# First layer's routing: the inverse deviation on ScalarE, GpSimd left with the scatters, the zero fill ahead of later x, and router logits in four column strips

### What does this kernel compute?

```python
x = x + 0.5 * ffn(layernorm(x), w_router, w_gate, w_up, w_down)
x = x + attn(layernorm(x), W_proj, A, Bp, D, W_delta, b_delta)
x = x + 0.5 * ffn(layernorm(x), w_router, w_gate, w_up, w_down)

def ffn(x, ...):                       # xt: 16384 x 256
    logits = xt @ w_router             # 32 experts
    probs = softmax(logits); top1 = argmax(probs); gate = probs[top1]
    pos = cumsum(onehot(top1), axis=0)[token, top1] - 1
    slot = where(pos < C, top1 * C + pos, dropped)
    buf[slot] = xt                     # E x C x H
    y = (silu(buf @ w_gate) * (buf @ w_up)) @ w_down
    return xt + where(accepted, y[slot] * gate, 0)
```

### What does the change do?

`Tail` gets new pieces, and `route` uses them. In `route` the moments' two small results come from VectorE, the power -1/2 is Exp(-0.5 Ln(.)) on ScalarE, with one table set loaded at the start, and the factors nb, s1 and s2 are made on VectorE. GpSimd does nothing but wait for the fill and scatter. The factors are held for three batches instead of two. In SyncE's queue the 16 fills come after the first batch's x, with one quarter of the second batch's x behind every four fills, and the third batch's x behind them all.

In both routing tails the logits are formed for four tiles (a pair p of units) at a time: the router weights are the stationary operand, each tile's product goes to its own 32 partitions of one PSUM bank, ScalarE copies the 128 x 128 result to SBUF, and one transpose puts it in the logits' bank. In `attention` the raw logits share the bank `BC` with the counts and with `sums`, with waits for it, and the steps of the selection move by one. The hunks that only replace `t % 2` by `t % XR`, count steps, or declare counters are left out.

```diff
-            def __init__(self, stack, tag, turn_banks, logit_banks, count_bank, groups, stream, slots):
-                self.bt, self.bl, self.bc = turn_banks, logit_banks, count_bank
+            def __init__(self, stack, tag, turn_banks, logit_banks, count_bank, raw_bank, groups, stream, slots):
...
                 self.bs = s([P, 2, gt, 6])
                 self.mv = s([P, 2, gt, 2])
-                self.rb, self.nb, self.ve, self.mn = (s([P, 2, TB]) for _ in range(4))
-                self.s1, self.s2 = s([P, 2, TB]), s([P, 2, TB])
+                self.rb, self.nb, self.ve, self.mn = (s([P, XR, TB]) for _ in range(4))
+                self.s1, self.s2 = s([P, XR, TB]), s([P, XR, TB])
                 self.xn = s([P, XR, TB, RW], F32, "xn")
-                self.xt = s([P, 2, HC, CH, P])
+                self.xt = s([P, 2, HC, 2 * CH, P])
...
 
+            def dve_moments(self, dve, g):
+                lo, hi = self.groups[g]
+                r, n = lo // NC % XR, CH * (hi - lo)
+                k = slice(CH * lo % TB, CH * lo % TB + n)
+                dve.wait_ge(self.stats_in.sem, self.stats_in.at(hi))
+                apart(dve)
+                for i in range(n):
+                    ins = dve.bn_aggr(self.mv[:, g % 2, i, :], self.bs[:, g % 2, i, :])
+                ins.then_inc(self.aggregated.sem, 1)
+                dve.wait_ge(self.aggregated.sem, self.aggregated.at(g + 1))
+                dve.tensor_scalar(self.mn[:, r, k], self.mv[:, g % 2, 0:n, 0], -1.0, None, ALU.mult)
+                dve.tensor_scalar(self.ve[:, r, k], self.mv[:, g % 2, 0:n, 1], EPS, None,
+                                  ALU.add).then_inc(self.stats.sem, 1)
+
+            def act_rstd(self, act, g):
+                lo, hi = self.groups[g]
+                t, r, n = lo // NC, lo // NC % XR, CH * (hi - lo)
+                k = slice(CH * lo % TB, CH * lo % TB + n)
+                if lo % NC == 0:
+                    act.wait_ge(self.ready.sem, self.ready.at(t - 2))
+                act.wait_ge(self.stats.sem, self.stats.at(g + 1))
+                apart(act)
+                act.activation(self.ln[:, 0:n], self.ve[:, r, k], ACT.Ln).then_inc(self.logged.sem, 1)
+                act.wait_ge(self.logged.sem, self.logged.at(g + 1))
+                act.activation(self.rb[:, r, k], self.ln[:, 0:n], ACT.Exp, scale=-0.5).then_inc(self.powered.sem, 1)
+
+            def dve_factors(self, dve, g):
+                lo, hi = self.groups[g]
+                t, r, n = lo // NC, lo // NC % XR, CH * (hi - lo)
+                k = slice(CH * lo % TB, CH * lo % TB + n)
+                if lo % NC == 0:
+                    dve.wait_ge(self.normed.sem, self.normed.at(NC * (t - 2)))
+                    dve.wait_ge(self.based.sem, self.based.at(NC * (t - 2)))
+                dve.wait_ge(self.powered.sem, self.powered.at(g + 1))
+                apart(dve)
+                dve.tensor_tensor(self.nb[:, r, k], self.mn[:, r, k], self.rb[:, r, k],
+                                  ALU.mult).then_inc(self.rdone.sem, 1)
+                dve.tensor_scalar(self.s1[:, r, k], self.rb[:, r, k], 0.5, 1.0, ALU.mult, ALU.add)
+                dve.wait_ge(self.rdone.sem, self.rdone.at(g + 1))
+                dve.tensor_scalar(self.s2[:, r, k], self.nb[:, r, k], 0.5, None,
+                                  ALU.mult).then_inc(self.scaled.sem, 1)
+
...
+                                         bias=self.nb[:, t % XR, k:k + 1], scale=self.rb[:, t % XR, k:k + 1])
                 ins.then_inc(self.normed.sem, 1)
 
             def act_evac(self, act, n):
+                p, o = n // 2, n % 2 * CH
                 act.wait_ge(self.turned.sem, self.turned.at(n + 1))
-                act.wait_ge(self.logits.sem, self.logits.at(n - 1))
-                act.copy(self.xt[:, n % 2].rearrange("p a b c -> p (a b c)"),
-                         ps[:, self.bt[n % len(self.bt)], :]).then_inc(self.evac.sem, 1)
+                act.wait_ge(self.raw.sem, self.raw.at(p - 1))
+                act.copy(self.xt[:, p % 2, :, o:o + CH, :],
+                         ps[:, self.bt[n % len(self.bt)], :].rearrange("p (a b c) -> p a b c", a=HC, b=CH)
+                         ).then_inc(self.evac.sem, 1)
+
+            def act_keep(self, act, p):
+                act.wait_ge(self.raw.sem, self.raw.at(p + 1))
+                act.wait_ge(self.logits.sem, self.logits.at(p - 1))
+                act.copy(self.lt[:, p % 2, :], ps[:, self.br, 0:P]).then_inc(self.kept.sem, 1)
 
...
-            def pe_logits(self, pe, n):
-                t = n // NC
-                pe.wait_ge(self.evac.sem, self.evac.at(n + 1))
-                if n % NC == 0:
+            def pe_raw(self, pe, p):
+                pe.wait_ge(self.evac.sem, self.evac.at(2 * p + 2))
+                pe.wait_ge(self.kept.sem, self.kept.at(p))
+                for h in range(HC):
+                    for i in range(2 * CH):
+                        ins = pe.matmul(ps[E * i:E * i + E, self.br, 0:P], WR[:, h, :], self.xt[:, p % 2, h, i, :],
+                                        start=(h == 0), stop=(h == HC - 1))
+                ins.then_inc(self.raw.sem, 1)
+
+            def pe_logits(self, pe, p):
+                t = 2 * p // NC
+                pe.wait_ge(self.kept.sem, self.kept.at(p + 1))
+                if 2 * p % NC == 0:
                     pe.wait_ge(self.shifted.sem, self.shifted.at(t + 1 - len(self.bl)))
-                for j in range(CH):
-                    k = CH * n % TB + j
-                    for h in range(HC):
-                        ins = pe.matmul(ps[:, self.bl[t % len(self.bl)], k * E:(k + 1) * E],
-                                        self.xt[:, n % 2, h, j, :], WR[:, h, :], start=(h == 0), stop=(h == HC - 1))
-                ins.then_inc(self.logits.sem, 1)
+                o = 2 * p % NC * CH * E
+                pe.transpose(ps[:, self.bl[t % len(self.bl)], o:o + P], self.lt[:, p % 2, :],
+                             IDENT).then_inc(self.logits.sem, 1)
 
...
                     sp.dma_start(DV[:], d_vec.to_broadcast([P, 1])).then_inc(s_w, 16)
-                    for q in range(4, 8):
-                        stream.load(sp, q)
                     sp.wait_ge(zeroed, 1)
                     for n in range(NFILL):
                         fill(sp, 0, slots1, n)
-                        if n % 2 == 1 and n // 2 < 4:
-                            stream.load(sp, 8 + n // 2)
+                        if n % 4 == 3:
+                            stream.load(sp, 4 + n // 4)
+                    for q in range(8, 4 * XR):
+                        stream.load(sp, q)
                     for q in range(NQ4):
                         stream.store(sp, q, tail.based)
                         if q >= 1 and q - 1 + 4 * XR < NQ4:
 
                 @block.gpsimd
                 def _(pool):
-                    tail.pool_setup(pool)
                     nc.gpsimd.memset(ZERO[:], 0.0).then_inc(zeroed, 1)
                     pool.wait_ge(s_const, 64)
-                    for S in range(-LEAD, NU + SCATTER):
-                        for g, (lo, hi) in enumerate(groups):
-                            if lo - LEAD == S:
-                                tail.pool_rstd(pool, g)
-                        if S == SCATTER:
-                            pool.wait_ge(filled[0], 16 * NFILL)
+                    pool.wait_ge(filled[0], 16 * NFILL)
+                    for S in range(SCATTER, NU + SCATTER):
                         for u in range(NC):
                             for t in batches(S, SCATTER + u):
                                 tail.pool_scatter(pool, t, (2 * u, 2 * u + 1))
                 def _(act):
                     tail.act_setup(act)
                     tail.based.grant(act)
-                    for S in range(NU + 12):
+                    nc.scalar.preload_act_table_set("natural_log_exp_and_others")
+                    for S in range(-LEAD, NU + 14):
+                        for g, (lo, hi) in enumerate(groups):
+                            if lo - LEAD + 1 == S:
+                                tail.act_rstd(act, g)
                         for t in batches(S, POST + 2):
                             tail.act_exp(act, t)
-                        if S < NU:
+                        if 0 <= S < NU:
                             tail.act_norm(act, S)
                         if 0 <= S - 1 < NU:
                             tail.act_evac(act, S - 1)
+                        if S % 2 == 1 and 0 <= S - 3 < NU:
+                            tail.act_keep(act, (S - 3) // 2)
                         if 0 <= S - BASE < NU:
                             tail.act_base(act, S - BASE)
 
                 def _(dve):
                     dve.wait_ge(s_const, 64)
                     tail.dve_setup(dve)
-                    for S in range(-LEAD, NU + 13):
+                    tail.rdone.grant(dve)
+                    for S in range(-LEAD, NU + 15):
                         for q in range(4):
```

(98 more changed lines are left out.)

### What does the profiler show before the change?

How to read it: one execution, slowest core, us unless ns; L and a number is a source line. 1 busy time by engine, 2 the same in 40 slices (tenths; PEclk the granted TensorE clock), 3 DMA queues, 4 the chain that set the end, 5 groups by cost and what they waited for, 6 DMA issues and landing times. The chain is left out here.

```text
span 1804.8 us, 32659 instructions
## 1 busy us (share of the span) xinstructions
PE 1493.9 (83%) x10834; PEld 1423.6 (79%) x10850; DVE 1146.6 (64%) x2961; ACT 1130.8 (63%) x2324; POOL 844.2 (47%) x1149
## 2 busy tenths in 40 slices
PE   4667650998999998569999999999818998998996
PEld 4556650888888898569999999999808888888886
DVE  3534531676766766458778878878616667666774
ACT  4667650666666666357877777777606666666664
POOL 3277774243343343323446666666762333343343
PEclk9655665999999999879999999999959999999998
DMA  9986543566566565240222222211114333443441
GB/s 364 374 287 215 170 151 102 172 218 199 172 217 195 178 214 195 96 133 13 71 67 72 88 84 75 86 52 49 65 43 132 106 121 107 129 126 103 142 126 33
DMA packets 196854, 250.09 MB, mean 139 GB/s; under 512 B 24618, under 2 KB 181976, under 8 KB 192592
## 3 DMA queue, kind: packets, MB, share of 16 engines
q1 hardware_dynamic: 169040, 204.23, 35.3%
q0 software_dynamic: 27648, 43.78, 7.0%
HBM read 128.05 MB, written 152.17 MB: 155 GB/s over the span
## 5 line engine op out<-in xcount | busy, mean ns | idle before, releaser
L796 PE MATMUL ps<-xs,ws 128*128 128x320 f32 x3072 | 471.8, 312 | 0.6 <-issue 0.6
L796 PEld LDWEIGHTS ps<-xs,ws 128*128 128x128 f32 x3072 | 454.6, 189 | 8.8 <-issue 4.1
L796 PE MATMUL ps<-ws,hs 128*128 128x256 f32 x1920 | 276.2, 291 | 78.4 <-DVE hs L719 68.7
L796 PEld LDWEIGHTS ps<-ws,hs 128*128 128x128 f32 x1920 | 241.3, 190 | 103.6 <-DVE hs L719 81.1
L280 POOL DMA_INDIRECT slots<-xn,r x256 | 258.6, 1010 | 114.8 <-issue 98.5
L631 POOL DMA_INDIRECT out<-ys,oidx x160 | 160.3, 1002 | 294.7 <-DVE ys L740 255.6
L631 POOL DMA_INDIRECT x_rows<-ys,oidx x160 | 160.7, 1005 | 293.1 <-DVE ys L740 253.7
L754 DVE TENSOR_TENSOR hf<-ps,sg 128x320 f32<-128x320 f32 x256 | 125.4, 490 | 240.2 <-ACT sg L684 143.6
L684 ACT ACTIVATE sg<-ps 128x320 f32<-128x320 f32 x256 | 111.6, 436 | 147.5 <-remote 82.0
L705 DVE TENSOR_TENSOR ws<-wraw,ws 128x512 fp32r<-128x512 f32 x192 | 132.9, 694 | 73.7 <-ACT ws L647 70.7
L654 ACT CAST xs<-ps 128x512 fp32r<-128x512 f32 (+1 forms) x192 | 97.7, 510 | 129.7 <-PE ps L789 129.7
(11 more groups left out here) (107 smaller groups left out, 2643.0 us busy)
## 6 DMA issues: line engine op xcount, KB each, us to landing
slots<-zero SPq DMA_DIRECT2D x32, 1300.0 KB, 20.7
xg<-slots SPq DMA_DIRECT2D x64, 650.0 KB
x<-in_x SPq DMA_DIRECT2D x32, 512.0 KB, 6.0
x_rows<-x SPq DMA_DIRECT2D x32, 512.0 KB
wraw<-in_w_gate SPq DMA_DIRECT2D x64, 256.0 KB
wraw<-in_w_up SPq DMA_DIRECT2D x64, 256.0 KB
wraw<-in_w_down SPq DMA_DIRECT2D x64, 256.0 KB
x<-x_rows SPq DMA_DIRECT2D x32, 512.0 KB, 5.3
```

The source lines that it names most:

```text
L796: ins = pe.matmul(dst, left(a, k), right(b, k), start=(n == 0), stop=(n == len(terms) - 1))
```

### What were the times without the change?

| | us |
|---|---|
| measured, median of 3 | 1799.12 |
| lowest, highest | 1798.09, 1800.3 |
| the profiled execution's own time | 1806.59 |
| its span on the core | 1804.8 |
| TensorE busy | 1493.9 (83%) |
| VectorE busy | 1146.6 (64%) |
| ScalarE busy | 1130.8 (63%) |
| GpSimd busy | 844.2 (47%) |

### Did it help?

Change in run time: +2.8%.

| | before | after |
|---|---|---|
| measured, median of 8 each | 1799.37 | 1850.24 |
| lowest, highest | 1798.09, 1802.15 | 1848.16, 1852.37 |
| span of the profiled execution | 1804.8 | 1848.4 |
| first experts ask for their first rows (end of the first route) | 307.7 | 367.0 |
| attention asks for its first x | 763.1 | 823.4 |

The ratio is 1.0281, with a 95% interval of 1.027 to 1.0292. By stage, from the start times of the loads in the last three lines: the first route takes 59.3 us more, the first experts 1.0 us more, attention 16.9 us less, the second experts 0.2 us more. That sums to the 43.6 us between the two spans. The profiled execution of before took 1806.59 us, 7 us more than its median and more than any of the eight in the table; where it lost them is not known, so each of these four differences is uncertain by as much.

What follows compares the result with a forecast made beforehand. The prediction took ScalarE to bound the first route and TensorE the attention stage. From 1799 us it took 20 us off for the route and 12 us for attention, giving 1767 us, between 1746 and 1793.

Steps and rivals of the forecast that it cites:

- What ScalarE costs: First route: ScalarE's work, including 5 us of exponentials and 17 us of new copies, Ln and Exp, comes near 198 us.
- That nothing else stood in its way: First route: with GpSimd's chains gone, ScalarE sets the pace, ending near 230 us instead of 255; 20 us taken off.
- GpSimd's 1.43 us for a scatter: First route: 14 scatters fill 20 us at the end, so 128 need about 128 x 1.43 = 183 us.
- The queue order as a loss of about 15 us inside ScalarE's time: First route: the second batch's x, now behind fills, loses about 15 us, counted in the end near 230 us.
- Attention 12 us faster: Attention, bound by TensorE: a pair's logits take near 1.5 us instead of 1.9, 32 pairs, 12 us off.
- The rival for "slower": Both routing tails and first route: strips not overlapping, shared-bank waits, late x give 1831 us; slower had chance 0.12.

### Why was the prediction wrong?

The prediction said that the first route would end some 20 us earlier, since GpSimd lost the chains of small operations and ScalarE's busy time, near 198 us, would then set the pace. The route ended 59.3 us later, at 367.0 us instead of 307.7.

The main cause of the measured slowdown is that GpSimd, freed of everything else, issues the 16 scatters of a batch in one unbroken run of 20.1 us, and that from about 5 us into such a run much of what TensorE finishes reaches ScalarE and VectorE late, by up to 15 us and often not before the run is over. ScalarE waited 60.9 us in all before its copy of the raw logits and 17.8 us before its copy of the turned tiles. Then the next batch's selection is late, GpSimd waits for it (107.4 us in all), and the next run begins only when it is done: a period of 37.6 us for a batch. With the scatters left out and all else kept, the period was 25.0 us and the route ended at 258.6 us. With a 2.3 us fill after every four scatters the kernel took 1836.4 us, with the same fills ahead of the run 1870.6 us: identical work, 34.2 us apart. The chains that the change took away had been what broke the runs: put back on GpSimd, they made the kernel 39.5 us faster than the change, at 1810.7 us (some of that is ScalarE's 8.3 us of Ln and Exp and a first scatter 7.1 us earlier).

Point by point:

- **What ScalarE costs: right.** The prediction gave 17 us for the new copies, Ln and Exp; they measured 8.4 + 4.1 + 4.2 = 16.7 us. The pace that the sum gave, 198 / 8 = 24.8 us for a batch, is what the kernel without scatters kept, 25.0 us, but in part by luck. Neighbouring instructions of ScalarE overlap by 0.1 us, so that it really worked for only 21.4 of each 25.0 us, and it waited 3.5 us once a batch before its Ln.
- **That nothing else stood in its way: wrong, and this is the step that failed.** The prediction added up GpSimd's 128 x 1.43 us and ScalarE's 198 us, took the larger, and treated the scatters as work beside the other engines. They are work in alternation with them: the period was 37.6 us, where the prediction's sum gives 24.8 us for ScalarE, and it is the 20.1 us of the scatters and 17.5 us of the other engines' work, one after the other. The trace of before had the sign. Of VectorE's eight waits for the counts, marked "remote", seven take 2.4 to 3.8 us, two of them ahead of any scatter, and one takes 16.5 us; it ended at 276.9 us, just after a run of 22 scatters from 246.3 to 274.2 us:

```profile
DVE r L411 <- remote: 40.4, 8, 16.5
```

- **GpSimd's 1.43 us for a scatter: too high, without effect.** Two scatters follow each other after 1.28 us; the 20 us window from which 1.43 was taken holds a pause of 1.9 us and a part of another. It was the smaller term either way.
- **The queue order as a loss of about 15 us inside ScalarE's time: mis-sized.** The first scatter came at 93.1 us instead of 77.9, which is those 15 us; but with the old order put back alone, the ratio to the kernel before fell from 1.028 to 1.014, some 25 us (on another chip, where the whole change was not run), for the first period between runs also shrank, from 38.6 to 26.9 us.
- **Attention 12 us faster: the right direction, and near by two errors that offset each other.** It took 16.9 us less by the two profiles, which are sure to no better than 7 us. The strips overlap more than the forecast's 1.5 us for a pair of units: a pair costs 0.91 us instead of 1.94 us, which frees 32 x 1.03 = 33 us where 12 were forecast. But only half of that reached the stage's time. TensorE's busy time in the stage fell by 27 us, from 524.0 to 496.9, and it now sits idle for 10 us more: 4.4 us in 380 us of the middle, where it had not been idle at all, and the rest near the stage's end. The Trainium skill, "TensorE: Matmul & The Clock Gate", section "Why this matters for your kernels", says that products with few output rows, placed at different groups of 32 PSUM partitions, run concurrently, and gives 2.38 times for three such tiles of 512 columns. The trace agrees: a matmul of 128 columns into one of four strips took 0.040 us of TensorE's time, and a full-width one in the same stretch 0.132 us, 3.3 times as long.
- **The rival for "slower"** was strips that do not overlap, a shared bank that makes TensorE wait 3 us in each of eight batches, and late x that eats the route's gain. The strips did overlap, and TensorE's 4.4 us of idle time in the middle of attention leave little for the bank. Late x did cost time, some 25 us. The right outcome was given 12%, in the main for the wrong reason.

The strips' round trip through ScalarE adds to the loss in the first route. With that route's logits formed as before, runs of 16 came 34.0 us apart instead of 37.6 and the ratio to the kernel before was 1.0193 instead of 1.0281; 62.8 us of such waits, now before the copy of the turned tiles, were still there. Undone one at a time, the three parts give 39.5 us (the chains back on GpSimd), about 16 us (the logits) and about 25 us (the queue order). They overlap, since each shortens the same alternation, and do not add up; the last two rest on a comparison between two chips.

What stays open is which part of the chip holds the signals: whether TensorE itself stands still or only its semaphore updates are late (the ends of its records are modelled), and whether the issuing on GpSimd or the scatters in flight do it. One sign, no proof, points to the first: a product recorded as ended at 250.9 us was released only at 266.4 us, 2.8 us after the run had ended and 0.6 us after TensorE had started its next product. No kernel with smaller rows, or with the same rows written by another queue, was tried, nor pauses shorter than 2.3 us.

### What carries over to other kernels?

When an engine is relieved of small work between DMA issues, ask what that work had been spacing out: a queue that issues in long runs can cost more than the work did. Before adding up busy times engine by engine, look in the trace of before at how long the others wait during the longest run of scatters. And where a stage alternates between two groups of engines, its time is nearer the sum of the two than the larger.

### What did the runs show of the hardware?

- In the six runs of 16 indirect DMAs issued by GpSimd (0.97 us each, 0.30 us apart), the first four delayed TensorE's signals by no more than 1.1 us; after that they arrived up to 15 us late, at 263.51 us for a product recorded as ended at 249.1 us. Of ScalarE's eleven longer waits for them, six ended as a run ended or within 3 us after it, five while it still went on. Signals from ScalarE to TensorE in the same stretch took 0.05 us. Runs of four with 3.2 us between them left ScalarE 3.5 us of such waits in the whole route, against 78.7 us.
- Float32 matmuls of 128 columns whose outputs lie in four different strips of 32 partitions cost 9.7 / 240 = 0.040 us each at the granted clock 1.00, and 128 x 128 ones 59.1 / 448 = 0.132 us.
